# Turned tiles over six PSUM banks, and a new order of the work around both boundaries of the attention loop

## The chip, the cores and the metric

One Trainium2 chip, one of its cores. The metric is the device time of one launch in microseconds (us). Engines: TensorE (PE, matmuls and transposes), VectorE (DVE), ScalarE (ACT), GpSimd (POOL) and SyncE (SP, which issues transfers). They run separate instruction streams and meet at semaphores: an instruction that waits holds everything behind it on its own engine.

## The reference

The input is x of 16 batches, 256 tokens, width 256, with a context of 256 tokens, width 512, per batch. Four blocks follow one another, each adding to the residual stream:

```python
x = x + xattn(ctx, layernorm(x), b, seq_len)      # 16 heads of 16; keys and values are the two halves of ctx
x = x + ffn_block(layernorm(x), ...)              # causal self-attention of 16 heads, then 8 experts, the best 2 per token
x = x + depool(layernorm(x), ctx, patch_lens)     # projection plus a decayed running sum of ctx
x = x + fp8_gemm(x)                               # a product in quantized numbers
```

The change lies in the first block and in the causal attention of the second. Each head computes softmax(q k^T + mask) v. Queries and keys are kept as sums of two bf16 numbers (a high and a low part), so that products of bf16 come near fp32.

## The kernel before

`build` runs four phases: setup, attention, experts, last. The change touches the attention phase only.

**Turns.** Attention is a software pipeline over batches. A turn `t` works on the cross-attention of batch t ("x", lag 0), on the projections and scores of the causal attention of batch t-1 ("c", lag 1), on its probabilities and outputs for batch t-2 (lag 2), and on the choice of experts for batch t-3 (lag 3). `run_turns` writes turns 0 to 3 out, loops over 4 to 14, and writes 15 to 18 out, on every engine alike.

**Rows of steps.** A turn has two rows of 16 steps. In the x row, step n computes scores of x for two heads into `s1[n % 2]` (`s1_step`, L834), which DVE reduces to negated maxima (`maxes`, L569); beside it PE recomputes the scores of c for batch t-2 with the maximum already subtracted into `s2[n % 2]` (`s2_step`, L864, with the mask of L843), ACT takes exponentials (`exps`, L443), and `pv_quad` (L879) multiplies them with the values into `ob`. In the c row the parts are exchanged: scores of c for batch t-1 (`s1_step`, L836), exponentials of x for batch t (`s2_step`, L860). The maximum gets into the second computation of the scores as extra rows of the query tile: `max_parts` (L576 to L582) splits it into three bf16 numbers.

**Turned tiles.** Before scores can be computed, queries and keys have to be transposed. `pairs` (L791) turns eight 128x128 blocks into a PSUM bank; a copy, `evac_pairs`, brings them to SBUF, on DVE (L561) or on ACT (L429). Per batch and kind there are six such fills: `kt0`, `kt1` (keys), `qt0`, `qt1` (queries), `m0`, `m1` (queries again, with the maximum in them). Thirteen uses more per turn go through PSUM banks in the same way: the turned outputs `back0`, `back1` (normalized by `normalize`, L592 and L594), the turned inputs `c_xt`, `c_at`, `c_nt`, the projections `c_qk0`, `c_qk1`, `c_v`, `c_wo`, the gate `c_gate` and the counts `r_cnt`. All of them share two banks, `tb[0]` and `tb[1]`. `T_USES` lists the uses of a turn in order with lag and bank; a writer waits until the use before it in its bank has been read (`t_wait_free`), a reader until its own is full (`t_wait_full`). The other six banks of PSUM are `s1` (two), `s2` (two) and `ob` (two).

**The order at the boundaries** is written out by hand on each engine. From x row to c row PE does `c_v`, the keys and queries of c, the m tiles of x, then the c row. From c row to the next x row it does `c_nt`, `back` of x, then in the next turn the keys and queries of x, the gate, the m tiles of c, then the x row. DVE has `c_stats` (L531, L537) and the low parts of c's keys and queries (`split_lo`, L552 and L556) at these places; ACT makes the high parts of c (`split_hi`, L418 and L425) near the x row's end out of fp32 copies `kf` and `qf` that it took from PSUM (L457, L458). POOL copies high parts to a second place (L317, L320), adds to the residual (`x_sum`, L338) and scatters rows to the experts (`r_scatter`, L378).

Of the kernel before, what the change touches and what calls it, by code (L numbers as in the profile page):

```python
# [14 lines left out]
P = 128  # L15
# [40 lines left out]
class Turn:  # L56
# [19 lines left out]
    ("x_kt0", 0, 1), ("x_kt1", 0, 0), ("x_qt0", 0, 1), ("x_qt1", 0, 0), ("c_gate", 3, 1), ("c_m0", 2, 0), ("c_m1", 2, 1),  # L76
    ("r_cnt", 3, 1), ("c_xt", 1, 0), ("c_qk0", 1, 1), ("c_v", 1, 0), ("c_qk1", 1, 1),
    ("c_kt0", 1, 0), ("c_kt1", 1, 1), ("c_qt0", 1, 0), ("c_qt1", 1, 1), ("x_m0", 0, 0), ("x_m1", 0, 1),
    ("c_back0", 2, 0), ("c_back1", 2, 1), ("c_at", 2, 0), ("c_wo", 2, 1), ("c_nt", 2, 0),
    ("x_back0", 0, 1), ("x_back1", 0, 0),  # L80
]

# [4 lines left out]
def ring_table(uses):  # L87

    table, count = {}, {}
    for i in range(B + LAGS):  # L90
# [12 lines left out]
def attention_phase(nc, io, keep, sem):  # L103
# [7 lines left out]
    T_PER = [sum(bank == n for _, _, bank in T_USES) for n in range(2)]  # L111
# [5 lines left out]
    with ExitStack() as ctx:  # L117
# [16 lines left out]
        qf = {k: sb(f"qf_{k}", [P, QT, D]) for k in "xc"}  # L134
# [10 lines left out]
        kf = sb("kf", [P, QT, D])  # L145
# [22 lines left out]
        t_full, t_free = [sem(f"t_full{n}") for n in range(2)], [sem(f"t_free{n}") for n in range(2)]  # L168
# [14 lines left out]
        CD1 = Steps(sem("c1_dve"), "stats aggr xh xin klo qlo m_hi m_res m_mid m_lo")  # L183
# [3 lines left out]
        CA1 = Steps(sem("c1_act"), "khi qhi")  # L187
# [100 lines left out]
        def _(pool):  # L288
# [24 lines left out]
            def split_copies(k, t, lag, order):  # L313
                for w in order:
                    if w == "k":
                        passed(pool, ACT_SPLIT[k], "khi", t, lag)
                        pool.tensor_copy(ks[k][:, :, :, DH:2 * DH], ks[k][:, :, :, 0:DH]).then_inc(POOL_SPLIT[k].sem, 1)  # L317
                    else:
                        passed(pool, ACT_SPLIT[k], "qhi", t, lag)
# [61 lines left out]
            def turn(t):  # L381
                if t.on(0):
# [16 lines left out]
                if t.on(0):  # L399
                    x_sum(t, 0)  # L400
# [6 lines left out]
        def _(act):  # L407
            act.wait_ge(s_set, 2)

            def split_hi(k, t, lag, which):  # L410
                if which == "k":
                    if k == "x":
                        act.wait_ge(s_ctx, (t.b(lag) + 1) * 16)
                    else:
                        t_wait_read(act, t, "c_qk1", lag)
                    t_wait_full(act, t, f"{k}_kt1", lag, 1)
                    src = ctxb[:, :, 0:D] if k == "x" else kf[:]
# [1398 lines left out]
```

## Time and profile before

| what | us |
|---|---|
| median of 3 runs (1731.26 to 1738.88) | 1733.75 |
| the profiled execution's own time | 1729.99 |
| its span, first to last instruction | 1728.3 |

Of the span PE is busy 1431.3, DVE 1112.0, ACT 711.9 and POOL 542.6. The mean granted clock of TensorE is 0.898 of its full 2.4 GHz. The page's strip of 40 slices shows the phases: setup in the first slice, attention to about slice 24, experts to about 34, then the last phase.

How to read it: in a timeline a line is a run of equal instructions with start, duration, engine, line of the program, what is written from what, count, and in brackets the idle time of that engine just before and who ended it. Busy times of PE are modelled ends of pipelined matmuls, so that neighbours overlap; waits count from these ends.

### The profile page before, as it was taken

What the parts mean: (1) busy time and instruction counts of PE and PEld (TensorE: products, weight loads), DVE (VectorE), ACT (ScalarE), POOL (GpSimd) and SP (SyncE); (2) the same over time, 40 slices, a digit from 0 to 9 for tenths busy, and PEclk for the clock granted to TensorE, in tenths of its full rate; (3) what the DMA queues carried; (4) which work ended last, traced back from release to release, by engine and by line L of the source; (5) the groups of instructions that cost most, each with busy time, mean ns of one, the idle gap of its engine ahead of it and who ended that gap; (6) DMA issues with size and microseconds to landing.
All of it is one profiled execution on the core that took longest, in us unless ns stands there. A gap on an engine that the chain in (4) does not pass through costs nothing. (4 is left out here: it accounts for less than half of the span.)

```text
span 1728.3 us, 40362 instructions
## 1 busy us (share of the span) xinstructions
PE 1431.3 (83%) x12368; PEld 928.8 (54%) x12385; DVE 1112.0 (64%) x2886; ACT 711.9 (41%) x1429; POOL 542.6 (31%) x653
## 2 busy tenths in 40 slices
PE   2788898888898888888888872999999999967775
PEld 1244444444444444444444432878888888855554
DVE  4576767767767767776666324666665555548887
ACT  1355445544454455454444222434344344412333
POOL 4221333322333233322331112454543000036662
PEclk9699889998989999999888755999999999978887
DMA  2200100100010001000000005333332111123332
GB/s 76 85 11 22 38 26 13 36 31 24 18 36 30 24 18 36 30 24 18 30 16 4 13 13 166 110 92 103 94 105 67 48 43 45 40 66 105 115 104 66
DMA packets 64492, 88.40 MB, mean 51 GB/s; under 512 B 7587, under 2 KB 52019, under 8 KB 64438
## 3 DMA queue, kind: packets, MB, share of 16 engines
q1 hardware_dynamic: 42566, 44.95, 8.5%
q0 software_dynamic: 10176, 31.47, 6.1%
q10 hardware_dynamic: 11696, 11.27, 1.9%
q8 instruction: 32, 0.52, 0.1%
q14 instruction: 22, 0.18, 0.0%
HBM read 56.70 MB, written 30.97 MB: 51 GB/s over the span
## 5 line engine op out<-in xcount | busy, mean ns | idle before, releaser
L443 ACT ACTIVATE prob<-s 128x512 f32<-128x512 f32 (+1 forms) x512 | 273.1, 543 | 342.8 <-PE s L864 201.2
L569 DVE TENSOR_REDUCE negm_x<-s 128x2 f32<-128x512 f32 x256 | 171.4, 684 | 95.2 <-PE s L834 94.0
L1369 DVE CAST hid_h<-hf 128x256 bf16<-128x256 f32 x312 | 99.1, 318 | 158.7 <-ACT hf L1304 156.5
L569 DVE TENSOR_REDUCE negm_c<-s 128x2 f32<-128x256 f32 (+1 forms) x256 | 137.8, 549 | 76.4 <-PE s L836 74.2
L1426 PE MATMUL hb<-nx_h,w_h 128*128 128x256 bf16 x624 | 171.4, 275 | 12.4 <-ACT hf L1304 9.3
L1304 ACT ACTIVATE hf<-hb,b 128x256 f32<-128x256 f32 x312 | 135.4, 474 | 101.3 <-PE hb L1426 81.8
L1441 PE MATMUL yb<-w_h,hid_h 128*128 x624 | 170.0, 272 | 5.6 <-DVE hid_l L1372 4.9
L1426 PE MATMUL hb<-nx_l,w_h 128*128 128x256 bf16 x624 | 171.1, 274 | 0.0
L1426 PE MATMUL hb<-nx_h,w_l 128*128 128x256 bf16 x624 | 171.0, 274 | 0.0
L1441 PE MATMUL yb<-w_h,hid_l 128*128 x624 | 170.1, 273 | 0.0
L1441 PE MATMUL yb<-w_l,hid_h 128*128 x624 | 170.0, 272 | 0.0
L1372 DVE TENSOR_TENSOR hid_l<-hf,hid_h 128x256 bf16<-128x256 f32 x312 | 134.8, 442 | 0.0
L834 PE MATMUL s<-kt_x,qt_x 52*128 52x256 bf16 x512 | 114.6, 315 | 16.0 <-DVE negm_x L569 12.1
L378 POOL DMA_INDIRECT xs<-xh,placeu x64 | 63.9, 999 | 173.6 <-DVE place L706 158.9
L905 PE MATMUL tb<-wqkv,nxt 128*128 128x512 f32 (+1 forms) x256 | 112.2, 565 | 0.6 <-ACT nxt L465 0.4
L864 PE MATMUL s<-qt_c,kt_c 64*128 64x128 bf16 x768 | 100.6, 248 | 8.5 <-DVE qt_c L561 8.4
L860 PE MATMUL s<-qt_x,kt_x 64*128 64x256 bf16 x512 | 99.2, 279 | 8.9 <-DVE qt_x L561 5.9
L825 PE MATMUL s<-cb 128*128 128x256 bf16 x256 | 73.0, 285 | 18.7 <-DVE negm_c L569 15.0
L836 PE MATMUL s<-kt_c,qt_c 52*128 52x128 bf16 x768 | 88.2, 223 | 0.0
L879 PE MATMUL ob<-prob,v_x 128*32 128x256 f32 x1024 | 83.4, 398 | 2.4 <-ACT prob L443 2.3
L843 PE MATMUL s<-cb 128*128 128x256 bf16 x256 | 82.0, 320 | 3.4 <-ACT prob L443 2.2
L879 PE MATMUL ob<-prob,v_c 128*32 128x256 f32 (+1 forms) x1024 | 83.2, 405 | 0.0
(291 smaller groups left out, 3003.5 us busy)
## 6 DMA issues: line engine op xcount, KB each, us to landing
wf<-in_fc POOLq DMA_DIRECT2D x28, 512.0 KB, 4.2
xt<-xs SPq DMA_DIRECT2D x39, 256.0 KB, 2.7
ys<-yt ACTq DMA_DIRECT2D x39, 256.0 KB, 2.1
ctxb<-in_ctx SPq DMA_DIRECT2D x16, 512.0 KB, 3.7
res<-in_x SPq DMA_DIRECT2D x16, 256.0 KB, 2.7
u_d<-uo SPq DMA_DIRECT2D x16, 256.0 KB, 2.3
u<-u_d SPq DMA_DIRECT2D x16, 256.0 KB, 2.8
out<-out_t SPq DMA_DIRECT2D x16, 256.0 KB, 2.5
```

The source lines that it names most:

```text
L443: act.activation(prob[:, n % NPT, :, lo:S], s2[n % 2][:, :, lo:S], ACT.Exp).then_inc(p_full, 1)
L569: v.tensor_reduce(negm[k][:, qq, h0:h0 + 3:2], s1[n % 2][:, :, 0:keys], AX.X, ALU.max, negate=True).then_inc(s1_free, 1)
L834: last = pe.matmul(out[:, j, :], q, kt[k][r0:r0 + 52, h // 2, :], start=True, stop=True)
L860: last = pe.matmul(out[:, j, :], key, qt[k][r0:r0 + HB, h // 2, :], start=True, stop=True)
L864: last = pe.matmul(out[:, j, qs_], key, qt[k][r0:r0 + HB, h // 2, qs_], start=False, stop=j == 1 and qq == QT - 1)
L879: last = pe.matmul(ob[32 * col:32 * col + 32, quad, lo:S], v1[k][:, kk, 4 * quad + col, :], prob[:, (2 * m + col % 2) % NPT, col // 2, lo: ...
L905: pe.matmul(out, lhs[:, k, tt * P:(tt + 1) * P], w[:, k, lo:lo + n], start=k == 0, stop=False)
L1304: act.activation(hf[:, f % NH, :], hb[f % NH][:, 0:SLOTS], ACT.Gelu, bias=b1[:, bass.ds(e * FT + f, 1)]).then_inc(s_gelu, 1)
L1369: v.tensor_copy(hid[0][:, f, :], hf[:, f % NH, :]).then_inc(s_hi, 1)
L1372: v.tensor_tensor(hid[1][:, f - 1, :], hf[:, (f - 1) % NH, :], hid[0][:, f - 1, :], ALU.subtract).then_inc(s_lo, 1)
L1426: last = pe.matmul(hb[f % NH][:, 0:SLOTS], w1[wp][:, one, k, f * P:(f + 1) * P].rearrange("p o f -> p (o f)"), nx[xp][:, k, :], start=i == ...
L1441: last = pe.matmul(out, hid[hp][:, f, k * P:(k + 1) * P], w2[wp][:, one, f, :].rearrange("p o d -> p (o d)"), start=False, stop=f == FT - ...
```

## The change

The turned tiles go through six banks: the two of before, and the four of the score steps (`s1[0]`, `s1[1]`, `s2[0]`, `s2[1]` are banks 2 to 5), which no step uses between two rows. The keys of x are turned at the end of the turn before. PE waits for the last reduction of a row (`scores_read`) before it turns tiles into these banks. The copies are dealt anew: in each boundary DVE takes three and ACT three, and the two normalizations of x stand between DVE's copies in the next turn. The high and low parts of c's keys and queries are made from the projection's PSUM bank directly (`c_high`, `c_low`), one token tile at a time, inside the x row; the fp32 copies `kf` and `qf["c"]` go. `c_stats` moves from the boundary to step 3 of the x row, the choice of experts one step later, the gate behind the first score step; `max_parts` of c goes ahead of `c_nt`. On POOL `x_sum` moves to the start of the next turn and `r_scatter` behind `x_norm`.

```diff
 T_USES = [
...
+    ("x_qt0", 0, 2), ("x_qt1", 0, 5), ("c_m0", 2, 4), ("c_m1", 2, 3), ("c_gate", 3, 1),
+    ("r_cnt", 3, 1), ("c_xt", 1, 0), ("c_qk0", 1, 1), ("c_qk1", 1, 0), ("c_v", 1, 1),
+    ("c_kt0", 1, 3), ("c_kt1", 1, 4), ("c_qt0", 1, 2), ("c_qt1", 1, 5), ("x_m0", 0, 4), ("x_m1", 0, 3),
     ("c_back0", 2, 0), ("c_back1", 2, 1), ("c_at", 2, 0), ("c_wo", 2, 1), ("c_nt", 2, 0),
-    ("x_back0", 0, 1), ("x_back1", 0, 0),
+    ("x_kt0", -1, 3), ("x_kt1", -1, 4), ("x_back0", 0, 1), ("x_back1", 0, 0),
 ]
...
+        banks = [t[:] for t in tb] + [t[:].rearrange("p h s -> p (h s)") for t in s1 + s2]
...
 # on POOL
             def turn(t):
+                if t.on(1):
+                    x_sum(t, 1)
...
-                if t.on(3):
-                    r_scatter(t, 3)
                 if t.on(1):
                     split_copies("c", t, 1, "kq")
                 if t.on(-1):
                     x_norm(t, -1)
+                if t.on(3):
+                    r_scatter(t, 3)
+                if t.on(-1):
                     split_copies("x", t, -1, "kq")
...
-                if t.on(0):
-                    x_sum(t, 0)
...
 # on ACT
+            def c_high(t, lag, tt):
...
+                got = banks[bank_of[name]].rearrange("p (w h d) -> p w h d", w=2, h=H)
+                act.activation(ks["c"][:, tt, :, 0:DH], got[:, 1], ACT.Copy)
+                act.activation(qs["c"][:, tt, :, 0:DH], got[:, 0], ACT.Copy, scale=DH ** -0.5).then_inc(CA1.sem, 1)
...
                 if x:
-                    evac_pairs(kt["x"], t, "x_kt1", 0, 1)
-                    evac_pairs(qt["x"], t, "x_qt1", 0, 1)
-                if t.on(3):
-                    c_gate(t, 3)
+                    evac_pairs(qt["x"], t, "x_qt0", 0, 0)
+                if c2:
+                    evac_pairs(qt["c"], t, "c_m1", 2, 1)
...
                 if c1:
-                    evac_pairs(kt["c"], t, "c_kt1", 1, 1)
-                    evac_pairs(qt["c"], t, "c_qt1", 1, 1)
+                    evac_pairs(kt["c"], t, "c_kt0", 1, 0)
+                    evac_pairs(qt["c"], t, "c_qt0", 1, 0)
+                if x:
+                    evac_pairs(qt["x"], t, "x_m1", 0, 1)
...
                 if x:
                     o_evac("x", t, 0)
+                if x_next:
+                    evac_pairs(kt["x"], t, "x_kt0", -1, 0)
...
 # on DVE
+            def c_low(t, lag, tt):
...
+                v.tensor_tensor(ks["c"][:, tt, :, 2 * DH:3 * DH], got[:, 1], ks["c"][:, tt, :, 0:DH], ALU.subtract).then_inc(CD1.sem, 1)
+                v.scalar_tensor_tensor(out=qs["c"][:, tt, :, DH:2 * DH], in0=got[:, 0], scalar=DH ** -0.5, in1=qs["c"][:, tt, :, 0:DH],
+                                       op0=ALU.mult, op1=ALU.subtract).then_inc(t_free[bank_of[name]], 1)
...
+                if c1:
+                    normalize("x", t, 1, [0])
                 if x:
-                    evac_pairs(kt["x"], t, "x_kt0", 0, 0)
-                    evac_pairs(qt["x"], t, "x_qt0", 0, 0)
+                    evac_pairs(qt["x"], t, "x_qt1", 0, 1)
                 if c2:
                     evac_pairs(qt["c"], t, "c_m0", 2, 0)
-                    evac_pairs(qt["c"], t, "c_m1", 2, 1)
                 if c1:
-                    c_stats(t, 1)
+                    normalize("x", t, 1, [1])
                 for n in range(STEPS):
...
+                    if c1 and n == 3:
+                        c_stats(t, 1)
+                    if c1 and n == 5:
                         c_center(t, 1, xh[:].unsqueeze(1), 3)
...
+                    if r and 8 <= n < 11:
+                        r_place(t, 3, n - 8)
+                    if c1 and n == 11:
+                        c_low(t, 1, 0)
+                    if c1 and n == 14:
+                        c_low(t, 1, 1)
                 if x:
                     max_parts("x", t, 0)
                 if c1:
-                    evac_pairs(kt["c"], t, "c_kt0", 1, 0)
-                    evac_pairs(qt["c"], t, "c_qt0", 1, 0)
+                    c_v(t, 1)
+                    evac_pairs(kt["c"], t, "c_kt1", 1, 1)
+                    evac_pairs(qt["c"], t, "c_qt1", 1, 1)
                 if x:
                     evac_pairs(qt["x"], t, "x_m0", 0, 0)
-                    evac_pairs(qt["x"], t, "x_m1", 0, 1)
...
+                if c1:
+                    max_parts("c", t, 1)
                 if c2:
                     c_nt(t, 2)
...
+                if x_next:
+                    evac_pairs(kt["x"], t, "x_kt1", -1, 1)
...
 # on PE
+            def scores_read(k, t, lag):
+
+                if t.ref - lag >= 0:
+                    pe.wait_ge(s1_free, ring(S1_TAB, t, k, lag, STEPS - 1) + 1)
...
                 if n == 0:
-                    for w in ("qt0", "qt1"):
+                    for w in ("kt0", "kt1", "qt0", "qt1"):
                         t_wait_read(pe, t, f"{k}_{w}", lag)
...
                 if x:
-                    k_pairs("x", t, 0)
                     q_pairs("x", t, 0)
-                if t.on(3):
-                    c_gate(t, 3)
                 if c2:
                     m_pairs("c", t, 2)
                 for n in range(STEPS):
...
+                    if t.on(3) and n == 0:
+                        c_gate(t, 3)
...
-                    if t.on(3) and n == 5:
+                    if t.on(3) and n == 7:
                         r_count(t, 3)
-                    if c1 and n == 6:
+                    if c1 and n == 7:
                         turn_over(xh, t, "c_xt", 1, lambda: passed(pe, CD1, "xh", t, 1))
-                    if c1 and n == 8:
+                    if c1 and n == 9:
                         c_qk(t, 1, 0)
                     if c1 and n == 12:
                         c_qk(t, 1, 1)
...
                     c_v(t, 1, 1)
+                if x:
+                    scores_read("x", t, 0)
                 if c1:
                     k_pairs("c", t, 1)
                     q_pairs("c", t, 1)
...
                 if c2:
                     turn_over(xh2, t, "c_nt", 2, lambda: passed(pe, CD2, "xh2", t, 2))
+                if c1:
+                    scores_read("c", t, 1)
+                if t.on(-1):
+                    k_pairs("x", t, -1)
                 if x:
                     back("x", t, 0)
```

## Rows read from the trace of the kernel before

**Rows 1.** The page, engines: busy us, share of the span, instructions.

```profile
PE 1431.3 (83%) x12368; PEld 928.8 (54%) x12385; DVE 1112.0 (64%) x2886; ACT 711.9 (41%) x1429; POOL 542.6 (31%) x653
```

**Rows 2.** Line L429: count, ns minimum/median/maximum, first and last start in us.

```profile
L429 ACT ACTIVATE kt_c<-tb x16: 1023/1023/1024, 94.3 to 967.2; 128x1024 bf16<-128x1024 bf16 x16
```

**Rows 3.** Stretches table, two turns: length, busy us by engine, granted clock, DMA share, GB/s.

```profile
442.32:502.64 60.32, 52.65 (x488) 26.94 (x489) 41.75 (x105) 28.95 (x57) 18.52 (x25) 0.89 0.08 26
502.64:559.29 56.65, 48.53 (x488) 25.70 (x489) 41.57 (x105) 28.94 (x56) 18.52 (x25) 0.97 0.09 28
```

**Rows 4.** Timeline of PE, boundary from c row to x row: start us, duration us.

```profile
525.22 0.66 PE L899 MATMUL tb<-cf,xh 128*128 128x128 f32 x4
526.65 1.09 PE L890 MATMUL tb<-cf,ot_x 128*128 128x128 f32 x8 [0.77 <-ACT ot_x L449]
528.55 1.24 PE L791 MATMUL tb<-cb,ks_x 128*128 128x128 bf16 x16 [0.82 <-DVE att_x L594]
...
531.37 1.06 PE L934 MATMUL tb<-wgate,n 128*128 128x8 f32 x8
...
534.65 0.40 PE L864 MATMUL s<-qt_c,kt_c 64*128 64x128 bf16 x4 [0.51 <-DVE qt_c L561]
```

**Rows 5.** Timeline of DVE, the same boundary.

```profile
524.17 1.27 DVE L569 TENSOR_REDUCE negm_c<-s 128x2 f32<-128x512 f32 x2
525.91 1.00 DVE L617 TENSOR_SCALAR n<-tb,lncol 128x256 f32<-128x256 f32 x2 [0.47 <-PE tb L899]
526.83 0.23 DVE L576 CAST qs_c<-negm_c 128x32 bf16<-128x32 f32 x1
...
527.78 0.26 DVE L592 RECIPROCAL rden_x<-tb 128x16 f32<-128x16 f32 x1
...
528.41 0.24 DVE L592 RECIPROCAL rden_x<-tb 128x16 f32<-128x16 f32 x1
...
534.51 0.74 DVE L531 BATCH_NORM_STATS2 st_c<-res 128x6 f32 x2
...
535.58 0.69 DVE L569 TENSOR_REDUCE negm_x<-s 128x2 f32<-128x512 f32 x1
```

**Rows 6.** Timeline of ACT, the same boundary.

```profile
525.43 1.08 ACT L449 ACTIVATE ot_x<-ob 128x512 f32<-128x512 f32 x2 [0.84 <-PE ob L879]
...
535.16 1.19 ACT L443 ACTIVATE prob<-s 128x512 f32<-128x512 f32 x2 [2.43 <-PE s L864]
```

**Rows 7.** Timeline of PE, boundary from x row to c row.

```profile
557.02 0.27 PE L906 MATMUL tb<-rows,cb 128*128 128x256 bf16 x1
558.19 1.07 PE L791 MATMUL tb<-cb,ks_c 128*128 128x128 bf16 x16 [0.89 <-DVE v_c L623]
...
563.51 0.39 PE L860 MATMUL s<-qt_x,kt_x 64*128 64x256 bf16 x2 [0.46 <-DVE qt_x L561]
```

**Rows 8.** Timeline of DVE, boundary from x row to c row.

```profile
557.44 0.69 DVE L623 COPY v_c<-tb 128x512 f32<-128x512 f32 x1 [1.01 <-PE tb L906]
...
563.38 0.41 DVE L569 TENSOR_REDUCE negm_c<-s 128x2 f32<-128x256 f32 x1
```

**Rows 9.** Timeline of ACT, boundary from x row to c row.

```profile
564.02 1.14 ACT L443 ACTIVATE prob<-s 128x512 f32<-128x512 f32 x2 [1.97 <-PE s L860]
```

**Rows 10.** Timeline of DVE inside the x row of that turn.

```profile
552.63 0.69 DVE L569 TENSOR_REDUCE negm_x<-s 128x2 f32<-128x512 f32 x1 [1.68 <-PE s L834]
```

**Rows 11.** Groups by line and form, DVE: busy us, mean ns, idle before.

```profile
L594 DVE TENSOR_TENSOR att_c<-tb,rden_c 128x256 f32<-128x256 f32 x32 | 13.6, 424 | 1.1
L556 DVE TENSOR_TENSOR qs_c<-qf_c,qs_c 128x512 bf16<-128x512 f32 x16 | 16.3, 1017 | 0.1
L556 DVE TENSOR_TENSOR qs_x<-qf_x,qs_x 128x512 bf16<-128x512 f32 x16 | 12.0, 748 | 1.0 <-ACT qs_x L425 0.9
```

**Rows 12.** Timeline of GpSimd in the c row.

```profile
509.89 0.20 POOL L311 TENSOR_TENSOR rs_x<-rs_x,any 128x2 f32<-128x2 f32 x1 [0.25 <-POOL rs_x L309]
```

**Rows 13.** Groups by line and form, GpSimd: busy us, mean ns, idle before.

```profile
L378 POOL DMA_INDIRECT xs<-xh,placeu x64 | 63.9, 999 | 173.6 <-DVE place L706 158.9 <-issue 14.6
```

More of the change, by code:

```diff
@@ L75 @@
 T_USES = [
-    ("x_kt0", 0, 1), ("x_kt1", 0, 0), ("x_qt0", 0, 1), ("x_qt1", 0, 0), ("c_gate", 3, 1), ("c_m0", 2, 0), ("c_m1", 2, 1),
-    ("r_cnt", 3, 1), ("c_xt", 1, 0), ("c_qk0", 1, 1), ("c_v", 1, 0), ("c_qk1", 1, 1),
-    ("c_kt0", 1, 0), ("c_kt1", 1, 1), ("c_qt0", 1, 0), ("c_qt1", 1, 1), ("x_m0", 0, 0), ("x_m1", 0, 1),
+    ("x_qt0", 0, 2), ("x_qt1", 0, 5), ("c_m0", 2, 4), ("c_m1", 2, 3), ("c_gate", 3, 1),
+    ("r_cnt", 3, 1), ("c_xt", 1, 0), ("c_qk0", 1, 1), ("c_qk1", 1, 0), ("c_v", 1, 1),
+    ("c_kt0", 1, 3), ("c_kt1", 1, 4), ("c_qt0", 1, 2), ("c_qt1", 1, 5), ("x_m0", 0, 4), ("x_m1", 0, 3),
     ("c_back0", 2, 0), ("c_back1", 2, 1), ("c_at", 2, 0), ("c_wo", 2, 1), ("c_nt", 2, 0),
-    ("x_back0", 0, 1), ("x_back1", 0, 0),
+    ("x_kt0", -1, 3), ("x_kt1", -1, 4), ("x_back0", 0, 1), ("x_back1", 0, 0),
 ]
+NBANK = 6
 LAGS = 3
@@ L89, in ring_table @@
     table, count = {}, {}
-    for i in range(B + LAGS):
+    for i in range(-1, B + LAGS):
         for name, lag, bank in uses:
@@ L110, in attention_phase @@
     bank_of = {name: bank for name, _, bank in T_USES}
-    T_PER = [sum(bank == n for _, _, bank in T_USES) for n in range(2)]
+    T_PER = [sum(bank == n for _, _, bank in T_USES) for n in range(NBANK)]
     res, gap, place, base, cf, cb = (keep[n] for n in ("res", "gap", "place", "base", "cf", "cb"))
@@ L614, in c_nt @@
                 t_wait_full(v, t, "c_gate", lag, 1)
-                src = tb[bank_of["c_nt"]][:].rearrange("p (k s) -> p k s", k=KD)
+                src = banks[bank_of["c_nt"]].rearrange("p (k s) -> p k s", k=KD)
                 for k in range(KD):
@@ L801, in q_pairs @@
             def q_pairs(k, t, lag):
-                passed(pe, DVE_SPLIT[k], "qlo", t, lag)
+                if k == "x":
+                    passed(pe, XD0, "qlo", t, lag)
+                else:
+                    t_wait_read(pe, t, "c_qk1", lag)
                 passed(pe, POOL_SPLIT[k], "qhi2", t, lag)
@@ L889, in back @@
                     for j in range(4):
[L890 removed]
+                        last = pe.transpose(banks[bank_of[name]][:, j * P:(j + 1) * P], ot[k][:, j, qq * P:(qq + 1) * P], idf)
                     last.then_inc(t_full[bank_of[name]], 1)
@@ L917, in c_v @@
                     t_wait_free(pe, t, "c_v", lag)
-                last = project(tb[bank_of["c_v"]][:, tt * D:(tt + 1) * D], nxt, wqkv, tt, 2 * D, D, RW_QKV + 2 * D)
+                last = project(banks[bank_of["c_v"]][:, tt * D:(tt + 1) * D], nxt, wqkv, tt, 2 * D, D, RW_QKV + 2 * D)
                 if tt == QT - 1:
@@ L925, in c_wo @@
                 for tt in range(QT):
-                    last = project(tb[bank_of["c_wo"]][:, tt * D:(tt + 1) * D], at, wo, tt, 0, D, RW_O)
+                    last = project(banks[bank_of["c_wo"]][:, tt * D:(tt + 1) * D], at, wo, tt, 0, D, RW_O)
                 last.then_inc(t_full[bank_of["c_wo"]], 1)
@@ L942, in r_count @@
                 tri, one = cb[:, CB_TRI:CB_TRI + P], cb[:, CB_ONE:CB_ONE + P]
-                out = tb[bank_of["r_cnt"]]
+                out = banks[bank_of["r_cnt"]]
                 pe.matmul(out[:, 0:E], tri, hot[:, 0, :], start=True, stop=True)
@@ L966, in turn @@
                 for n in range(STEPS):
-                    if c2:
+                    if c2 and n > 0:
                         s2_mask("c", t, 2, n)
@@ L970, in turn @@
                         s1_step("x", t, 0, n)
+                    if t.on(3) and n == 0:
+                        c_gate(t, 3)
+                    if c2 and n == 0:
+                        t_wait_read(pe, t, "c_m0", 2)
+                        s2_mask("c", t, 2, n)
                     if c2:
```

136 lines of the change are left out of this document (57 added, 79 removed).

## The prediction, made before the change was run

> **What bounds the kernel now.** The page's engine summary comes first: TensorE (PE) is busy for 83% of the span, VectorE (DVE) 64%, ScalarE (ACT) 41% [rows 1]. That is an average over four phases, so I went to the phase that the change touches. The row by source line for ACT's copies of `c_kt1` gives its length: one copy per batch, the first at 94.3 and the last at 967.2 us, so 15 turns took 872.9 us, 58.2 us each [rows 2]. The chain of waits is no help here: it ends in the last phase and names no line of attention. So I took two single turns out of the stretches table [rows 3]. One has 60.32 us at a granted clock of 0.89, its neighbour 56.65 us at 0.97. DVE's busy time is nearly the same in both, PE's differs by 4.1 us: the same work at the lower of TensorE's two levels. All else below is read from the timelines of the shorter turn, where the two boundaries can be followed instruction by instruction.
>
> What the reader is to see in them: inside a row of steps PE is nearly always busy, at the boundaries no engine is. At the boundary from the c steps to the x steps the last score matrix of the old row has been reduced at 525.44 (524.17 + 1.27) and the first of the new one starts at 535.58 [rows 5]; ACT copies `ot` at 525.43 and comes to the next exponential at 535.16 [rows 6]. Between, PE waits 0.77 for `ot`, 0.82 for the normalized output and 0.51 before the first exponent step, its short tails not counted [rows 4]. Every turned tile goes through two banks, so PE, then a copy, then PE again. At the boundary from x to c, PE has finished `c_v` at 557.3, waits 0.89 for DVE to copy it out, and reaches the first x exponent step at 563.51 [rows 7]; DVE's first c reduction is at 563.38 [rows 8] and ACT's exponentials restart at 564.02 [rows 9].
>
> **Boundary c to x, step by step** (on the clock of that turn). PE's order becomes: `c_nt`, `x_kt0`, `x_kt1`, `x_back0`, `x_back1`, the end of the turn, `x_qt0`, `x_qt1`, `c_m0`, `c_m1`, score step 0, gate, exponent step 0.
> PE: `c_nt` starts at 525.22 as now. Its four fp32 transposes issue in about 0.5 (half of the 1.09 that eight of them take in [rows 4]). The 16 bf16 transposes of a pair take 1.07 with their last one's tail [rows 7], about 0.9 when something follows at once. So `x_kt` fills to 526.7. The new wait for the last reduction (525.44) has passed by then.
> ACT: `ot` 525.43 to 526.5 [rows 6], then `x_kt0`, 1.02 [rows 2], to 527.5.
> DVE: the running maximum's parts now come before `c_nt`. Start to start they take 0.95 and `c_nt` takes 0.92 [rows 5], so `c_nt` is read at 527.4 and `x_kt1` (0.69, as the copy in [rows 8]) at 528.1.
> PE: `x_back1` shares a bank with `c_nt` and so runs from about 527.6 to 528.1. Then nothing makes PE wait: q to 529.0, m to 529.95 (their banks were read at 527.5 and 528.1).
> DVE: first normalize (0.63 start to start, [rows 5]) to 528.8, `x_qt1` to 529.9, `c_m0` to 530.5, second normalize to 531.2: **first x reduction at 531.2 instead of 535.58, 4.35 earlier**. ACT: `x_qt0` to 529.7, `c_m1` 530.1 to 531.15. PE does score step 0 and the gate (1.06, [rows 4]) meanwhile, to 531.45, and the first exponential starts at about 532.1 instead of 535.16, 3.0 earlier. Bounds for this: 1.6, if only the two longest waits (0.77 and 0.82) go, and 3.4, all of PE's idle time with its tails.
>
> **What the x row pays for it.** `c_stats` stood in the boundary (534.51 to 535.58 start to start, 1.07, [rows 5]) and now stands after reduction 3, where DVE works without gaps and sets the pace: +1.07. The counts (`r_place`) move from step 7 to 8 and free the bank that `c_qk0` needs; PE reaches `c_qk0` at step 9 a little before they are done: I estimate +0.6 from the order of the reductions ahead of it. `c_low` replaces two subtractions in the boundary by four of half the width inside the row; nearest is the product from PSUM at 0.424 each [rows 11]. The first pair, 0.85, falls where DVE now idles 1.68 for `c_qk1` [rows 10], so I cost it at nothing; uncovered it is 0.85. The second pair comes after reduction 14 and runs beside PE's last products and `c_v` (2.3 us), which need nothing of it. ACT loses work: two copies of 128x512 per turn go. Net from the last x exponential to the thirteenth x step: -4.35 + 1.07 + 0.6 = **-2.65** (bounds: -1.8 with the first `c_low` uncovered, -3.3 with the counts on time).
>
> GpSimd copies `ks_c` beside the second `c_low`. DVE's subtraction `qs_c`, which has such a copy beside it today, takes 1.017 in the mean, the same operation on `qs_x` 0.748 [rows 11]. By that ratio the second pair would take 0.3 us more a turn, 5 us in 15 turns if nothing covered it; it stands beside `c_v`, and I take nothing. The Trainium skill (GPSIMD Engine Reference, Key points) says that the two engines contend where the VectorE instruction works in a two-port mode or reads two operands from SBUF; `c_low` reads one of its two from PSUM, so by the rule the 5 us would not arise even uncovered.
>
> **Boundary x to c.** The first to go is the 0.89 wait: `c_kt` starts at 557.1 in the score and exponent banks, not behind `c_v`'s copy. 32 transposes of k and q need no wait: 1.8, to 559.0. The subtractions that DVE did here (1.017 for one, [rows 11]) are gone, so the parts of the maximum come ahead of `c_v`'s copy, which ends at 558.1 as now (557.44 + 0.69, [rows 8]). DVE copies `c_kt1` to 558.85, `c_qt1` to 559.8, `x_m0` to 560.45; ACT `c_kt0` to 558.8, `c_qt0` to 559.8, `x_m1` 560.05 to 561.05. PE: m to 559.95, c score step 0 to 560.5 (first c reduction 560.6, was 563.38), x exponent step 0 from 561.15, first exponential at 561.55, was 564.02: **-2.45** (bounds -1.3, if only the 0.89 and the last handover of 0.46 go [rows 7], and -2.8, with the tails of four handovers).
>
> **Moves at nothing.** GpSimd's four scatters move from ahead of the c copies to behind `x_norm` (ends at 510.1, [rows 12]); one takes (63.9 + 14.6) / 64 = 1.23 with its issue [rows 13], so they end at about 515, behind them the copies for x and `kext`, 2 us more. `x_kt` needs these after the row's last reduction, 525.44: some 8 us of cover. `c_xh2`, which waits until the rows have landed, stands ahead of the last two reductions. `x_sum` becomes the first thing of the next turn; `x_v` and `c_norm` queue behind it, `c_stats` waits for it and comes three reductions later. SyncE's context load waits for the same GpSimd step as now and has the whole c row to land. The loop's end lies between `x_back` and `x_qt` on PE instead of ahead of `x_kt`; today PE waits 0.82 across that end for DVE [rows 4], which hides what it may cost. I take nothing; uncovered it is at most those 0.82, 12 us in all, inside the range.
>
> **Sum.** -2.65 - 2.45 = -5.1 us a turn, bounds -3.1 to -6.1. Both boundaries are complete in 15 turns; the ragged first and last turns I leave out (a boundary without its x or c half gains less, 1 to 2 us). 15 x 5.1 = 76. The profiled execution took 1729.99 us (span 1728.3), 3.8 under the median of 1733.75. 1730 - 76 = 1654; a little for that offset: **1655**. With the bounds alone 1638 to 1684.
>
> **Rivals.**
> 1. *The low clock goes too.* By the clock column [rows 3] the short turn has 2 x 0.03 x 56.65 = 3.4 us at 1.2 GHz, the long one 2 x 0.11 x 60.32 = 13.3; the difference of 9.9 costs 3.67, that is 0.37 per us. Without any, a turn would be 55.4, 2.8 under the mean of 58.2. For it: the boundary in which PE idles most shrinks by a third. Against: the first half of the x row, where DVE sets the pace and PE waits, stays. Most of it gone: 15 x 2.3 more, 1620.
> 2. *The x row gives half back.* DVE's added work in the row (1.07 + 0.85, and the later counts) delays `c_qk` further, as everything after it is bound by PE. Half of 5.1 remains: 1692.
> 3. *PE was the pace all along*, and what is gained in waits comes back in the c row: 15 x 0.5, 1722. Against: PE's waits named in [rows 4, 7] are real idle time.
> 4. *Slower: the low clock spreads over the whole x row.* DVE's extra work there leaves PE more idle, and every transposed tile becomes one unbroken run. At 0.37 per us the forecast's 5.1 are used up when a turn has 14 us more of the low clock; at half a turn of it, 28 us, 20 more than the mean of the two turns (8.3), it costs 7.4, net +2.3 a turn, 1765.
>
> **How the numbers follow.** Forecast 0.55; rival 1 0.18; rival 2 0.16; rival 3 0.05; rival 4 0.06. What a measurement can tell from no change is 0.5%, 9 us. Rival 3 lies on both sides of that bound, 0.02 and 0.03. Faster 0.91, same 0.03, slower 0.06. The range takes in rivals 1 and 2: 1615 to 1700; what is left out is rival 3, rival 4 and the tails.
>
> **What would show it.** Right: the first x reduction 5.8 us after the last c one has ended (10.1 now); the first x exponential 1 us behind the first c reduction and 4.3 behind `c_v`'s last product (6.7 now); turns of 51 to 55 us; PE without a named wait between `x_qt0` and score step 0; the x row, first to last reduction, longer by 1.5 to 2. Wrong in the x row: DVE waits over 2 us at `c_qk0`, or PE's `c_qk0` waits for `base`. Wrong on clock: the granted clock below 0.85 in the x rows, or 1.00 there. The prediction fails as a whole if turns stay above 57 us.

## The result, and the profile after

The changed kernel takes 1622.62 us (median of four runs, 1609.40 to 1628.61), against 1735.09 (four runs, 1731.26 to 1738.88) measured beside it: a ratio of 0.9339, 95% interval 0.9302 to 0.9377, or 112 us less. The forecast was 1655 with a range of 1615 to 1700. So sign and range held, and the likeliest value was 32 us too high. The profiled execution took 1628.61 (span 1626.9), and the sum that the prediction made against the profiled execution of before gave 1654: 25 us are to be found.

Below, the page of the kernel after, engines: busy us, share of the span, instructions. It answers to [rows 1].

```profile
PE 1389.1 (85%) x12384; PEld 919.4 (57%) x12385; DVE 1090.3 (67%) x2886; ACT 721.7 (44%) x1429; POOL 524.8 (32%) x653
```

PE has 42 us less busy time at about the same number of instructions. Its work did not shrink; more of it ran at the higher of its two clock levels. The page cannot say where, so the next view is the stretches table over the eleven turns between the third and the fourteenth start of an x row behind a c row, which neither the pipeline's filling nor its emptying disturbs. Columns: stretch, length, busy us of PE, PEld, DVE, ACT, POOL with instructions, granted clock, DMA share, GB/s. First the kernel before:

```profile
240.50:887.10 646.60, 553.61 (x5373) 289.32 (x5385) 457.93 (x1146) 318.16 (x617) 203.76 (x275) 0.93 0.08 27
```

The same eleven turns of the kernel after, and then two single turns of it, which answer to [rows 3]:

```profile
226.76:797.11 570.35, 518.90 (x5381) 282.31 (x5381) 441.03 (x1145) 324.58 (x617) 195.07 (x275) 0.98 0.09 30
...
435.90:488.94 53.04, 50.06 (x492) 26.73 (x491) 40.26 (x106) 29.66 (x57) 17.74 (x25) 0.90 0.09 30
488.94:540.29 51.35, 46.34 (x491) 25.31 (x490) 40.02 (x106) 29.46 (x57) 17.73 (x25) 1.00 0.10 31
```

Eleven turns went from 646.60 to 570.35, 76.3 us less, 6.93 a turn where 5.1 was forecast. The granted clock went from 0.93 to 0.98. The two single turns do the same instructions; the first has a stretch at 1.2 GHz, the second has none. Before, every x row had such a stretch near its start; after, nine of the fourteen x rows that follow a c row have none. Below, a row or turn without such a stretch is called undisturbed. The share changes from one execution to the next: the four runs of the changed kernel go from 1609.40 us at a mean granted clock of 0.935 (over the whole program) to 1628.61 at 0.915, and the profile is that of the slowest.

The boundary from c to x, on PE (start us, duration us, engine, line, operation, out<-in, count, idle before and its releaser), in an undisturbed turn, as in [rows 4]:

```profile
534.38 0.66 PE L919 MATMUL tb<-cf,xh 128*128 128x128 f32 x4
535.01 1.05 PE L803 MATMUL s<-cb,ks_x 128*128 128x128 bf16 x16
535.90 0.60 PE L910 MATMUL tb<-cf,ot_x 128*128 128x128 f32 x4
536.68 0.66 PE L910 MATMUL tb<-cf,ot_x 128*128 128x128 f32 x4 [0.17 <-DVE n L626]
537.36 1.06 PE L803 MATMUL s<-cb,qs_x 128*128 128x128 bf16 x16
538.26 1.06 PE L803 MATMUL s<-cb,qs_c 128*128 128x128 bf16 x16
539.39 0.39 PE L854 MATMUL s<-kt_x,qt_x 52*128 52x256 bf16 x2
```

Of the three waits in [rows 4] (0.77, 0.82, 0.51) one of 0.17 is left. The keys of x (L803, `ks_x`) run while ACT copies `ot`, and from `qs_x` to the first scores (L854) nothing waits. DVE in the same stretch and just behind it:

```profile
533.34 1.28 DVE L578 TENSOR_REDUCE negm_c<-s 128x2 f32<-128x512 f32 x2
...
540.29 0.68 DVE L578 TENSOR_REDUCE negm_x<-s 128x2 f32<-128x512 f32 x1
540.88 1.74 DVE L691 TENSOR_SCALAR eqb<-cf,bounds 128x256 bf16<-128x256 f32 x2
...
544.75 0.72 DVE L532 BATCH_NORM_STATS2 st_c<-res 128x6 f32 x2
```

The last c reduction ends at 534.62, the first x reduction starts at 540.29: 5.67 us, where [rows 5] have 10.14. ACT's first exponential of the row starts at 541.33, 6.95 behind the start of `c_nt` (before 9.94, from 525.22 to 535.16 in [rows 4, 6]).

The boundary from x to c, PE and then DVE and ACT, against [rows 7 to 9]:

```profile
551.98 1.98 PE L925 MATMUL tb<-wqkv,nxt 128*128 128x512 f32 x4 [1.27 <-DVE base L703]
...
563.26 0.27 PE L926 MATMUL tb<-rows,cb 128*128 128x256 bf16 x1
563.37 1.06 PE L803 MATMUL s<-cb,ks_c 128*128 128x128 bf16 x16
...
567.44 0.38 PE L880 MATMUL s<-qt_x,kt_x 64*128 64x256 bf16 x2 [0.65 <-issue]
```

```profile
561.04 0.68 DVE L578 TENSOR_REDUCE negm_x<-s 128x2 f32<-128x512 f32 x1
...
563.69 0.69 DVE L632 COPY v_c<-tb 128x512 f32<-128x512 f32 x1 [0.84 <-PE tb L926]
...
566.82 0.42 DVE L578 TENSOR_REDUCE negm_c<-s 128x2 f32<-128x256 f32 x1 [0.18 <-PE s L856]
```

```profile
567.93 1.14 ACT L439 ACTIVATE prob<-s 128x512 f32<-128x512 f32 x2 [0.59 <-PE s L880]
```

The keys of c are turned at once behind `c_v` (563.37; before there was a wait of 0.89 for its copy), the first c reduction comes 5.1 us behind the last x one (561.72 to 566.82; before 8.56), and the first x exponential 4.4 us behind `c_v` (563.53 to 567.93; before 6.7). The first line of the PE fence is the price: `c_qk0` waits 1.27 for the counts.

### The profile page after: what moved, and what is told of

Same layout as the page of the kernel before. It is cut to its first block and busy times, and to the rows that moved or that the text cites. A ratio compares the mean times of both kernels' runs of the same rounds, so it can differ in the third digit from the quotient of the medians.

```text
span 1626.9 us, 40347 instructions
## 1 busy us (share of the span) xinstructions
PE 1389.1 (85%) x12384; PEld 919.4 (57%) x12385; DVE 1090.3 (67%) x2886; ACT 721.7 (44%) x1429; POOL 524.8 (32%) x653
## 5 line engine op out<-in xcount | busy, mean ns | idle before, releaser
L1397 DVE CAST hid_h<-hf 128x256 bf16<-128x256 f32 x312 | 104.2, 336 | 155.9 <-ACT hf L1332 153.9
L854 PE MATMUL s<-kt_x,qt_x 52*128 52x256 bf16 x512 | 106.7, 296 | 21.9 <-DVE negm_x L578 17.5
L925 PE MATMUL tb<-wqkv,nxt 128*128 128x512 f32 (+1 forms) x256 | 108.6, 550 | 13.9 <-DVE base L703 13.3
L880 PE MATMUL s<-qt_x,kt_x 64*128 64x256 bf16 x512 | 101.3, 284 | 12.1 <-issue 10.1
L884 PE MATMUL s<-qt_c,kt_c 64*128 64x128 bf16 x768 | 94.5, 236 | 0.7 <-ACT qt_c L425 0.7
L845 PE MATMUL s<-cb 128*128 128x256 bf16 x256 | 73.1, 285 | 19.0 <-DVE negm_c L578 14.9
L1571 POOL DMA_INDIRECT yg<-ys,where x64 | 70.5, 1101 | 30.7 <-DVE res L1648 16.3
L863 PE MATMUL s<-cb 128*128 128x256 bf16 x256 | 77.3, 302 | 3.1 <-ACT prob L439 2.4
```

Source lines behind the costliest of these rows:

```text
L854: last = pe.matmul(out[:, j, :], q, kt[k][r0:r0 + 52, h // 2, :], start=True, stop=True)
L880: last = pe.matmul(out[:, j, :], key, qt[k][r0:r0 + HB, h // 2, :], start=True, stop=True)
L884: last = pe.matmul(out[:, j, qs_], key, qt[k][r0:r0 + HB, h // 2, qs_], start=False, stop=j == 1 and qq == QT - 1)
L925: pe.matmul(out, lhs[:, k, tt * P:(tt + 1) * P], w[:, k, lo:lo + n], start=k == 0, stop=False)
L1397: v.tensor_copy(hid[0][:, f, :], hf[:, f % NH, :]).then_inc(s_hi, 1)
```

## The experiments

All times are medians; each ratio is taken against the kernel before, measured beside it. "Gap" is the time from the end of a row's last reduction to the start of the next row's first; "row" is first to last reduction.

**New order, old two banks.** `T_USES` of the changed kernel with every bank number folded to 0 and 1, both normalizations of x in one place, and three waits on the turned tiles left out:

```diff
-    ("x_qt0", 0, 2), ("x_qt1", 0, 5), ("c_m0", 2, 4), ("c_m1", 2, 3), ("c_gate", 3, 1),
+    ("x_qt0", 0, 1), ("x_qt1", 0, 0), ("c_m0", 2, 1), ("c_m1", 2, 0), ("c_gate", 3, 1),
...
-                    normalize("x", t, 1, [0])
+                    normalize("x", t, 1, [0, 1])
```

> The changed kernel with its new order and its new deal of the copies, but all turned tiles in the old two banks (both normalizations of x then stand ahead of DVE's first copy, so that the two banks do not lock). Theory: banks and order each do a part, since PE again waits for the copy two tiles back: the gap between the last c reduction and the first x reduction goes from 5.67 us (changed kernel) to about 8, the one from x to c from 5.11 to about 7.5, 4 to 5 us a turn, 1690 us. Rival, the order does nearly all: gaps stay under 6.5 and the time under 1645. Other rival, the banks do nearly all: gaps back at 10.1 and 8.6, the time above 1710.

Measured: 1660.74, ratio 0.9582 (0.9521 to 0.9642). Gaps 7.33 into x and 6.54 into c, x row 21.48, turns 54.7. The granted clock over the eleven turns is 0.99. The order alone gives more than was expected of it.

**Six banks, old order.** The kernel before with the six banks, PE's wait `scores_read`, and the mask of the first exponent step moved behind the first score step; nothing else moved:

```diff
-    ("x_kt0", 0, 1), ("x_kt1", 0, 0), ("x_qt0", 0, 1), ("x_qt1", 0, 0), ("c_gate", 3, 1), ("c_m0", 2, 0), ("c_m1", 2, 1),
+    ("x_kt0", 0, 3), ("x_kt1", 0, 4), ("x_qt0", 0, 2), ("x_qt1", 0, 5), ("c_gate", 3, 1), ("c_m0", 2, 4), ("c_m1", 2, 3),
```

> The kernel before with its order and its deal of copies, only the turned tiles in six banks (and the waits that this needs: for the last reduction of a row, and the first masked step behind the first score step). Theory: the waits for bank reads go (0.89 at c_v, 0.82 at the normalized output, the short ones), DVE's chain of copies, c_stats and the subtractions stays: gap c to x 7.3 instead of 10.1, x to c 7 instead of 8.6, 4 us a turn, 1675 us. Rival, the banks do nearly all: 1640 or less. Rival, the order does nearly all: 1715 or more.

Measured: 1665.57, ratio 0.9599 (0.954 to 0.9657). Gaps 7.88 and 6.55, x rows 20.7 to 23.4, granted clock 0.93 as before. So the order alone is worth 73 us and the banks alone 68; together they give 112, less than the 141 of both, because they remove some of the same handovers (the gap into c is 6.5 with either and 5.1 with both). What they do not share is the clock: in these profiles the order raises it, the banks don't.

**A filled x row, on both kernels.** One bf16 product of 512 columns, whose result nobody reads, after each of the steps 1 to 6 of the x row (1 to 5 in the kernel before), so that PE has less idle time there:

```diff
+                    if c1 and 1 <= n < 7:
+                        fill(t, 1)
```

> The kernel before with the same extra product after each of steps 1 to 5 of the x row. It measures what the low clock costs the kernel before, and so how much of the change's gain is clock. Theory: x rows of 19.2 us instead of 19.2 to 22.9, turns of about 56.3, time 1735 - 15 x 2 = 1705; the distance between this kernel and the changed one with the same products is then the gain at equal clock, some 5.3 us a turn, 80 to 95 us. Rival, the low clock stays: 1735 or more.

> The changed kernel with one extra bf16 product (128x128 by 512 columns, into the bank that c_xt fills later, read by nobody) after each of steps 1 to 6 of the x row, where PE waits for DVE. Theory: the low clock of some x rows comes from PE's idle time in these steps; the x rows then all run at 2.4 GHz, 21.4 us each from first to last reduction, none of 23.1, and the time falls by 10 to 20 us to about 1605. Rival, the clock depends on something else (the transposes of the boundary): x rows of 23.1 remain, time the same or 5 us more. Rival, the extra products stand in the way: x rows above 22 at full clock.

Measured: before with the fill 1711.02, ratio 0.9867 (0.9807 to 0.9928); after with the fill 1614.71, ratio 0.9314 (0.9257 to 0.9371). The eleven turns of each, the kernel before with the fill first:

```profile
239.30:866.00 626.70, 540.30 (x5437) 282.66 (x5434) 457.44 (x1147) 318.60 (x617) 203.81 (x275) 0.98 0.08 27
```

```profile
216.10:784.90 568.80, 527.76 (x5447) 283.11 (x5447) 441.15 (x1146) 325.10 (x617) 195.10 (x275) 0.99 0.09 30
```

More work for PE, and a shorter time: about 23 us on the kernel before (1733.78 beside it), where nine of the fourteen x rows are now undisturbed, at 19.25. On the changed one it is 8 us, which its interval does not separate from the change without the fill (0.9302 to 0.9377); ten rows are undisturbed there, at 21.43, and two still take 23.1. Both theories held in kind and promised more. At 0.98 and 0.99 the clock of the two is nearly alike, and a turn goes from 56.97 to 51.71: **5.26 us**, where the prediction summed 5.1. Single undisturbed turns say the same. The first line is the kernel before with the fill, the second the changed kernel without it:

```profile
696.04:752.70 56.66, 48.43 (x497) 25.57 (x495) 41.60 (x106) 28.95 (x57) 18.53 (x25) 1.00 0.08 28
540.29:591.69 51.40, 46.35 (x491) 25.37 (x491) 40.06 (x105) 29.46 (x57) 17.73 (x25) 1.00 0.09 31
```

The other 1.67 of the measured 6.93 goes with the clock, 18 us over the eleven turns, in this one pair of executions.

**`c_stats` back in the boundary.** The changed kernel, one move undone:

```diff
                     normalize("x", t, 1, [1])
+                    c_stats(t, 1)
...
-                    if c1 and n == 3:
-                        c_stats(t, 1)
```

> The changed kernel with c_stats back in the boundary, after the second normalization and ahead of the first x reduction. Theory: it then waits for GpSimd's x_sum (1.26 us, which starts when that normalization ends) and takes 1.07 itself, so the gap from the last c to the first x reduction grows from 5.67 by about 2.5 to 8.2, the row loses 1.04, net 1.5 us a turn, 15 turns, 1645 us. Rival, its place does not matter, because the row pays what the boundary saves: 1622 within 5 us.

Measured: 1651.26, ratio 0.9519 (0.948 to 0.9558), gap into x 8.48. DVE there:

```profile
552.30 0.75 DVE L532 BATCH_NORM_STATS2 st_c<-res 128x6 f32 x2 [1.65 <-POOL res L340]
...
553.37 0.68 DVE L578 TENSOR_REDUCE negm_x<-s 128x2 f32<-128x512 f32 x1
```

And its turn in the stretches table:

```profile
498.80:553.40 54.60, 49.92 (x489) 26.50 (x489) 39.82 (x107) 29.52 (x56) 17.44 (x25) 0.91 0.09 29
```

Of the 2.81 us of gap, 1.07 are `c_stats` and 1.65 its wait for GpSimd's `x_sum`, which needs the second normalization just ahead. PE pays as well. Its third score step waits 1.56 for the late first reduction, and from there on its products run at the low clock (0.39 for what takes 0.28 in an undisturbed row):

```profile
554.11 0.39 PE L853 MATMUL s<-kt_x,qt_x 52*128 52x256 bf16 x1 [1.56 <-DVE negm_x L578]
```

The low clock is back in all fourteen x rows that follow a c row, and the mean over the eleven turns is 0.91.

**Banks of `c_qk0`, `c_qk1`, `c_v` exchanged**, so that `c_qk0` doesn't stand behind the counts:

```diff
-    ("r_cnt", 3, 1), ("c_xt", 1, 0), ("c_qk0", 1, 1), ("c_qk1", 1, 0), ("c_v", 1, 1),
+    ("r_cnt", 3, 1), ("c_xt", 1, 0), ("c_qk0", 1, 0), ("c_qk1", 1, 1), ("c_v", 1, 0),
```

> The changed kernel with c_qk0 and c_v in bank 0 and c_qk1 in bank 1, so that c_qk0 follows c_xt, which it needs anyway, and not the counts. Theory: the 1.27 us that PE waits for DVE's base ahead of c_qk0 go, and as PE sets the pace from there on, the x row falls from 21.43 to about 20.3: 1.1 a turn, 16 us, 1606. Rival, DVE sets the pace there (it needs the same reductions and counts): the wait moves to the next score step, time the same.

Measured: 1612.00, ratio 0.9291 (0.9252 to 0.9329). The undisturbed x row is 20.10 instead of 21.43, as the theory had it. But seven of the fourteen rows that follow a c row have the low clock and take 22.6 to 23.6, and the granted clock over the eleven turns is 0.96. Of the 20 us that fifteen rows would give, 11 are left, and the interval does not separate these from the change without the swap.

**`r_ends` behind the third reduction**, where it doesn't run beside GpSimd's `x_sum`:

```diff
-                    if r and n == 0:
+                    if r and n == 2:
                         r_ends(t, 3)
```

> The changed kernel with r_ends two steps later, at step 2 of the x row instead of step 0. At step 0 it takes 1.74 us for two, beside GpSimd's x_sum, where the kernel before had 0.61. Theory: beside no GpSimd work it takes 0.61 again, DVE sets the pace there, x row 20.4 instead of 21.43: 1.1 a turn, 1606. Rival, another DVE instruction meets x_sum in its place (the reductions from PSUM) and pays the same: time the same.

Measured: 1618.26, ratio 0.9328 (0.929 to 0.9366), x row 21.46. DVE:

```profile
531.09 0.68 DVE L578 TENSOR_REDUCE negm_x<-s 128x2 f32<-128x512 f32 x1
532.59 1.53 DVE L578 TENSOR_REDUCE negm_x<-s 128x2 f32<-128x512 f32 x2 [0.82 <-PE s L854]
534.03 0.61 DVE L691 TENSOR_SCALAR eqb<-cf,bounds 128x256 bf16<-128x256 f32 x2
```

`r_ends` fell from 1.74 to 0.61, so the contention is real, and the row gained nothing: DVE now waits 0.82 for PE's second score step, which stands behind the gate. The slow `r_ends` had hidden that wait.

**Both moves, bank swap and `r_ends`.**

> Both together, the bank swap and r_ends at step 2. Theory: the two lie one after the other on the way (DVE's first half, then PE from c_qk0), so they add: x row about 19.3, 2.2 a turn, 1590 us. Rival, they are the same time seen twice (c_qk0 waits for the counts, which r_ends delays): no better than the better of the two.

Measured: 1613.28, ratio 0.931 (0.9269 to 0.9352); undisturbed x row 20.13, the same as with the swap alone: the rival held.

**Bank swap and fill together.**

> Changed kernel with the three banks of c_qk0, c_qk1, c_v exchanged (as in the bank swap) and one more bf16 product of 512 columns after each of the x steps 1 to 6, whose result nobody reads (as in the fill on the changed kernel). Theory (the bank swap takes 1.3 us out of every x row, and what ate it was the lower clock in half of the rows, which the fill takes away): x rows of 20.1 us in nearly all turns, turns of 50.1, so 15 x 1.3 = 20 us under the fill alone, about 1595. Rival (the extra products stand in the way of the earlier c_qk0, since bank 0 is now its bank and theirs): x rows of 20.8 to 21.4 and the time of the fill alone, 1610 to 1615.

Measured: 1591.56 (five runs, 1583.59 to 1595.38), ratio 0.9215 (0.919 to 0.9239). The x row is 20.02 or 20.03 in eleven of the fourteen that follow a c row. Its `c_qk0` on PE's timeline, then one of its turns in the stretches table:

```profile
521.37 1.98 PE L930 MATMUL tb<-wqkv,nxt 128*128 128x512 f32 x4
```

```profile
461.10:511.10 50.00, 47.41 (x498) 25.61 (x497) 40.09 (x106) 29.55 (x57) 17.72 (x25) 1.00 0.09 31
```

`c_qk0` has no wait in brackets, and the clock is at its higher level for the whole turn. The theory held, and this is the fastest kernel of the study.

**GpSimd's scatters back ahead of its c copies.**

```diff
+                if t.on(3):
+                    r_scatter(t, 3)
                 if t.on(1):
                     split_copies("c", t, 1, "kq")
```

> Changed kernel with one thing undone: GpSimd's four scatters stand ahead of its two c copies again. The places are ready at 555.4 in the turn at 506 to 558, so the scatters (4 x 1.23) run from 555.7 to 560.6 and the copies from 560.9 to 562.1 instead of 560.2 to 561.4; TensorE turns the first k tile at 563.4. Theory (the move of the scatters is worth nothing by itself): the same time, 1615 to 1630, the gap from the last x to the first c reduction stays at 5.1. Rival (the copies come too late): that gap grows by 0.5 to 1, the time by 8 to 15, 1630 to 1640.

Measured: 1617.73, ratio 0.9342 (0.9301 to 0.9383); the gap into c stays at 5.11. GpSimd in one turn:

```profile
556.49 0.96 POOL L380 DMA_INDIRECT xs<-xh,placeu  x1 [0.30 <-ACT qs_c L456]
557.45 0.62 POOL L319 COPY ks_c<-ks_c 128x512 bf16<-128x512 bf16 x1
```

The copies follow the last scatter at once and are still done before PE needs them. The move of the scatters is worth nothing by itself that these runs can show. This profile has the low clock in nine of the fourteen rows (five in the changed kernel's) at about the same median time, so one profile does not fix the share.

**Swap, fill, `r_ends` behind the third reduction, and the gate behind score step 1.**

```diff
-                    if t.on(3) and n == 0:
+                    if t.on(3) and n == 1:
                         c_gate(t, 3)
```

> Bank swap and fill as above, with the comparison r_ends behind the third reduction instead of the first (as before), and the eight small gate products behind score step 1 instead of score step 0 on TensorE (ScalarE's copy of their result one step later too). Theory (with r_ends moved, what holds the second and third reduction is score step 1 behind the gate, 0.8 us): that wait goes, x rows of about 19.4 us, turns of 49.4, some 10 us under the bank swap with fill, 1585. Rival (the row's first half is paced by VectorE's own work, which is unchanged): x rows stay at 20.1, 1595.

Measured: 1622.57, ratio 0.9386 (0.936 to 0.9411), so 31 us slower than swap and fill alone. The undisturbed row is 20.96. PE and DVE at its start:

```profile
525.51 0.38 PE L884 MATMUL s<-qt_c,kt_c 64*128 64x128 bf16 x4 [0.34 <-ACT qt_c L425]
...
526.04 0.39 PE L854 MATMUL s<-kt_x,qt_x 52*128 52x256 bf16 x2
526.36 1.06 PE L959 MATMUL tb<-wgate,n 128*128 128x8 f32 x8
```

```profile
526.46 0.69 DVE L578 TENSOR_REDUCE negm_x<-s 128x2 f32<-128x512 f32 x1 [0.51 <-PE s L854]
528.53 0.69 DVE L578 TENSOR_REDUCE negm_x<-s 128x2 f32<-128x512 f32 x1 [1.37 <-PE s L854]
```

Both theories missed. The exponent step 0 (L884) waits for ACT's copy `c_m1`, which the gate had covered; score step 1 queues behind it, and score step 2 behind the gate. The one wait of DVE (0.82) became two (0.51 and 1.37), and the low clock came back in eight of the fourteen rows.

## Why the prediction was right, and where it was short

**Boundary c to x: right.** Forecast: 5.8 us from the last c reduction to the first x one, first exponential 3.0 earlier, no named wait from `x_qt0` to score step 0. Measured: 5.67, 2.99, none. The bounds of 1.6 and 3.4 were worked out from PE's idle time; the sum took the 4.35 of the first reduction instead, and 4.47 came.

**Boundary x to c: right.** Forecast 4.3 us from `c_v` to the first x exponential, which is 1 us behind the first c reduction. Measured 4.4 and 1.11.

**The x row: the sum came out by luck, the terms did not.** Forecast +1.67 up to step 13 (counted from 0); measured 17.05 to 18.57, +1.52. Of its parts, `c_stats` is as said. `c_qk0` waits 1.27 for `base`, where 0.6 was taken; the prediction named that wait as a sign that the row had gone wrong, and the bank swap shows it to be worth 1.33. Other terms were not in the sum at all and nearly cancel: `r_ends` (`eqb` below) went from 0.61 to 1.74, and the second centring of the row (`xin`, from 549.70) from 0.73 to 1.15, as they now stand beside GpSimd's operations of 128x512 (`xin` beside `uo`, from 549.11); `idf` and `chosen` became shorter, as they no longer do. Two of these meetings, on GpSimd and DVE, first `idf` before, then `r_ends` after (its line stands above, 540.88):

```profile
538.82 1.26 POOL L358 TENSOR_TENSOR uo<-ctxb,ginit_s 128x512 f32<-128x512 f32 x1
538.91 1.20 DVE L670 CAST idf<-idx 128x4 f32<-128x4 uint32 x1
...
540.59 1.26 POOL L340 TENSOR_TENSOR res<-res,att_x 128x512 f32 x1 [7.65 <-DVE att_x L603]
```

Groups by line, DVE (busy us, mean ns, idle before), first the kernel before, then after:

```profile
L670 DVE CAST idf<-idx 128x4 f32<-128x4 uint32 x16 | 15.0, 937 | 0.1
L682 DVE TENSOR_SCALAR eqb<-cf,bounds 128x256 bf16<-128x256 f32 x32 | 9.7, 345 | 0.0
L674 DVE TENSOR_TENSOR chosen<-cf,idf 128x32 f32<-128x32 f32 x16 | 8.4, 524 | 0.0
```

```profile
L679 DVE CAST idf<-idx 128x4 f32<-128x4 uint32 x16 | 2.5, 159 | 0.1
L691 DVE TENSOR_SCALAR eqb<-cf,bounds 128x256 bf16<-128x256 f32 x32 | 25.1, 825 | 0.0
L683 DVE TENSOR_TENSOR chosen<-cf,idf 128x32 f32<-128x32 f32 x16 | 2.9, 183 | 0.0
```

Counted over the phase, 15.4 us are lost in `eqb` and 7.9 in `xin` (11.8 to 19.7), and 18.0 are won in `idf` and `chosen`. From step 13 to the last reduction the row grew by another 0.67, the second `c_low`, so as a whole it is 2.19 longer (19.24 to 21.43), a little over the 1.5 to 2 that was to show the prediction right. From step 13 to the end of `c_v` it is 4.66 before and 4.67 after, so that pair is hidden, as said.

**`c_low` beside GpSimd's copies: right.** Its mean is 0.416 us per half, the estimate from the nearest row was 0.424. The rule of the Trainium skill (GPSIMD Engine Reference, Key points) that the prediction set against the ratio of [rows 11] agrees with the trace. The same rule fits the two tables of DVE above: `chosen` has two inputs in SBUF, and the Trainium skill (VectorE: DVE Perf Modes, Mode 2×_2P) counts single-input copies and `tensor_scalar` on fp32 in SBUF among the operations that can use both read ports. Which mode they ran in, no run here shows.

**The c row: nothing, as said.** From its first to its last reduction it takes 0.46 more (18.73 to 19.19), but only because the first reduction now comes earlier against the first x exponential (1.11 ahead of it, before 0.64): the second c reduction stands behind x's exponent step 0, and that behind ACT's copy `x_m1`. From the first x exponential, where the forecast's term ends, to the end of the last c reduction it is 18.08 in both (564.02 to 582.10 and 567.93 to 586.01). So the measured terms are -4.47 + 1.52 - 2.33 = -5.28, where the forecast had -4.35 + 1.67 - 2.45, and the fill gives 5.26.

**The step that failed is the clock.** The sum has no term for it: it took each turn's share of the low clock as unchanged. The share fell. Of the 76.3 us won in the eleven turns, 11 x 5.26 = 58 are there at equal clock, and 18 come with the clock. The prediction had this as its rival 1, with a chance of 0.18, and rival 1 is what came on top of the 5.1: the granted clock of 0.93 and 0.98 means about 90 us at 1.2 GHz in the eleven turns before and 23 after, and the sign that the prediction named for it, 1.00 in the x rows, came in nine of fourteen. That the range still held owes to rival 1 being inside it.

The price in rival 1 was too high, 2.3 us a turn where 1.67 were measured. It put a turn without the low clock at 55.4. The fill shows 56.66, as long as the short turn of [rows 3] took with its 3.4 us at 1.2 GHz: there they cost hardly anything, so 0.37 per us is no constant of this kernel. (The fill's own products add nothing that shows: on the changed kernel the undisturbed row is 21.43 with and without them.)

Against rival 1 stood that DVE's pace in the first half of the row stays and PE waits there. That pace did stay, and the clock rose all the same. The experiments point to what comes ahead of the row. In the three kernels with `c_stats` in the boundary and no fill (before, six banks, `c_stats` back) none of the fourteen rows is undisturbed, at 0.93, 0.93 and 0.91. In the six with it in the row and no fill, five to eleven are, at 0.96 to 0.99. But the gap into x goes the same way: 10.1, 7.9 and 8.5 us in the three, 7.3 or less in the six. Which of the two matters was not separated, and neither is enough alone, as the fill on the kernel before changes neither and leaves nine rows undisturbed.

**The ragged ends were under-counted.** From the first x reduction to the start of the eleven turns 13.1 us were won where three turns' 15.3 stood in the sum; from the last x row to the last places 9.8, where one turn's 5.1 stood. The prediction said that a boundary without its x or c half would gain 1 to 2 us. It did: the last from c to x, without an x half, gained 1.96 from the start of `c_nt` to the first exponential (6.98 to 5.02), and the last from x to c 2.05 from the end of `c_v` to the first reduction (5.35 to 3.30). They were left out of the sum all the same.

Together, against the 76.5 of the sum: 20.2 more in the eleven turns, 2.2 less ahead of them, 4.7 more at the end, 0.6 ahead of the first x reduction and 1.6 behind the last place: the 25 us.

**Rivals 2, 3 and 4** fell: the x row gave back 1.52 up to step 13 where the sum had 1.67, the c row nothing, and the low clock shrank where rival 4 had it spread.

What stays open is why, in the changed kernel, two turns with the same instructions (the two in the fence above) get different clocks. The fill and the boundary ahead of the row move the share. The bank swap leaves both as they are and has the low clock in seven rows (0.96), the scatters' run in nine (0.96), so what decides it in a single turn is not shown.

## What to carry to other kernels

PSUM banks that stand idle between two rows of work can carry the transposes there, but banks and order cut partly the same waits (68 and 73 alone, 112 together), so their gains don't add up. Before a moved step is booked at nothing, look at both ends: what it waits for at its new place (`c_stats` for `x_sum`, 1.65), and which later wait its old delay was hiding (`r_ends` and the gate, 0.82). And where TensorE's clock drops after a boundary, price that boundary twice, at equal clock and with the clock; a row of products that nobody reads measures the second part, and several executions of it are needed, as the share changes between them.

## What the runs showed of the hardware

- Extra TensorE work made the kernel before faster by 23 us, and the kernel with the bank swap by 20 (1612.00 to 1591.56; ratios 0.9291 and 0.9215, the intervals apart); on the changed kernel alone the 8 us are not clear of noise. The granted clock over the eleven turns rose with it, from 0.93 to 0.98, from 0.96 to 1.00 and from 0.98 to 0.99.
- The clock fell without a long wait of PE. In the changed kernel's turn at 435.90 it is 1.00 up to 438.90 and 0.56 in the microsecond behind that. From the end of the last c reduction, 430.21, to there PE's longest single wait is 0.41 us. The Trainium skill (TensorE: Matmul & The Clock Gate, Part 1, the section on PSUM-queue depth-cycling) describes a kernel whose short idle times between groups of products make the clock swing between its two levels; this turn fits that.
- A small DVE operation can be held as long as a large one when GpSimd works beside it: the cast of 128x4 numbers took 0.94 us in the mean before and 0.16 after. In the turn shown it began 0.09 us after GpSimd's operation of 128x512 had begun, and ended 0.03 us after that had ended. GpSimd pays too: its copy `ks_c` took 1.00 us in the mean with DVE's subtraction out of SBUF beside it, and 0.61 with `c_low`, which reads one operand from PSUM. Groups by line, GpSimd, before and then after:

```profile
L317 POOL COPY ks_c<-ks_c 128x512 bf16<-128x512 bf16 x16 | 16.1, 1004 | 44.0 <-ACT ks_c L418 44.0
```

```profile
L319 POOL COPY ks_c<-ks_c 128x512 bf16<-128x512 bf16 x16 | 9.7, 609 | 158.5 <-ACT qs_c L457 158.5
```
